# Three late groups of a two-layer pre-normalised multiply: whole float32 matmuls, and two residuals on GpSimd

**Profiler page.** How to read it: one execution, slowest core, us unless ns; L and a number is a source line. 1 busy time by engine, 2 the same in 40 slices (tenths; PEclk the granted TensorE clock), 3 DMA queues, 4 the chain that set the end, 5 groups by cost and what they waited for, 6 DMA issues and landing times.

```text
span 139.2 us, 2222 instructions; the slowest of 8 cores (133.5 to 139.5 us)
## 1 busy us (share of the span) xinstructions
PE 116.6 (84%) x672; PEld 107.3 (77%) x672; DVE 117.2 (84%) x301; ACT 102.1 (73%) x153; POOL 100.2 (72%) x53
## 2 busy tenths in 40 slices
PE   5953999379979797998998899889998889979850
PEld 4733799389978796987987889888987789877740
DVE  1256939975699759999999999999999999999992
ACT  3255969899689997998998979779447973564400
POOL 2006073799777949798799999799999679999000
PEclk9995599955599959999999999999999999999996
DMA  3999999999300400310340040044400005345454
GB/s 99 224 296 284 311 342 350 330 318 314 119 0 0 169 0 0 134 40 0 145 196 0 0 170 4 2 169 177 169 0 0 2 16 202 144 173 218 203 216 188
DMA packets 5339, 19.93 MB, mean 143 GB/s; under 512 B 848, under 2 KB 848, under 8 KB 5328
## 3 DMA queue, kind: packets, MB, share of 16 engines
q1 hardware_dynamic: 5328, 19.80, 40.5%
HBM read 10.36 MB, written 9.44 MB: 142 GB/s over the span
## 4 chain that ended last, share of the span: by engine, by line
DVE 55%; PE 22%; issue 10%; DMA 6%; POOL 3%; SPq 1%; DVEq 0%; POOLq 0%
DVE z_ps L526 30%; DVE x_sb L534 17%; PE z_ps L412 9%; DMA b_in<-b 6%; PE s_ps L400 5%; PE z_ps L419 4%; PE stat_ps L382 2%; POOL x_lo L351 2%; DVE w_sum L445 1%; DVE mean_w L485 1%; DVE stat_ps L479 1%; POOL x_hi L340 1%; DVE squared_mean L470 1%; DVE beta L508 1%; PE stat_ps L384 1%
## 5 line engine op out<-in xcount | busy, mean ns | idle before, releaser
L351 POOL TENSOR_TENSOR x_lo<-x_sb,x_hi 128x1152 fp32r<-128x1152 f32 x31 | 82.7, 2676 | 21.8 <-ACT x_hi L267 13.2
L526 DVE SCALAR_TENSOR_TENSOR z_ps<-z_ps,beta,s_sb 128x576 f32<-128x576 f32 x64 | 52.3, 818 | 8.3 <-PE z_ps L412 7.7
L298 ACT ACTIVATE s_sb<-s_ps,s_bias,inv_var 128x1152 f32<-128x1152 f32 x32 | 41.8, 1307 | 18.6 <-PE s_ps L400 9.9
L534 DVE TENSOR_TENSOR x_sb<-z_ps,x_sb 128x576 f32<-128x576 f32 x64 | 48.2, 754 | 1.1
L412 PE MATMUL z_ps<-x_hi,wt_hi 128*128 128x288 f32 x128 | 30.8, 323 | 8.5 <-DVE x_sb L534 8.4
L281 ACT ACTIVATE act_junk<-x_sb 128x1152 bf16<-128x1152 f32 x31 | 35.7, 1153 | 1.5 <-DMA x_sb<-x 1.5
L412 PEld LDWEIGHTS z_ps<-x_hi,wt_hi 128*128 128x128 f32 x128 | 22.1, 197 | 13.4 <-issue 13.1
L412 PE MATMUL z_ps<-x_hi,wt_lo 128*128 128x288 f32 x128 | 28.0, 301 | 0.0
L412 PE MATMUL z_ps<-x_lo,wt_hi 128*128 128x288 f32 x128 | 28.0, 301 | 0.0
L400 PE MATMUL s_ps<-x_hi,ones 128*128 128x384 f32 x96 | 23.8, 359 | 2.2 <-DVE x_lo L544 1.2
L400 PE MATMUL s_ps<-x_lo,ones 128*128 128x384 f32 x96 | 23.4, 354 | 0.0
(11 more groups left out here) (46 smaller groups left out, 63.4 us busy)
## 6 DMA issues: line engine op xcount, KB each, us to landing
x_sb<-x SPq DMA_DIRECT2D x16, 576.0 KB, 16.4
out<-x_sb SPq DMA_DIRECT2D x15, 576.0 KB, 2.9
w_in<-w SPq DMA_DIRECT2D x2, 448.0 KB, 8.1
out<-x_sb SPq DMA_DIRECT2D x2, 288.0 KB, 2.1
b_in<-b SPq DMA_DIRECT2D x2, 3.5 KB, 9.6
```

The source lines that it names most:

```text
L298: nc.scalar.activation(s_sb[:, p % S_RING].rearrange("p (k n) -> p k n", k=S_BANKS), s_ps[:, :, 0:S_COLS], ACT.Identity, scale=inv_var[:, ...
L351: nc.gpsimd.tensor_tensor(x_lo[:, p % LO_RING], x_sb[:, g], hi_of(layer, g).bitcast(F32), ALU.subtract).then_inc(lo_ready, 1)
L526: nc.vector.scalar_tensor_tensor(out=z, in0=z, scalar=beta[:, column:column + 1], in1=unit_of(s_sb[:, p % S_RING], a), op0=ALU.add, op1=AL ...
L534: nc.vector.tensor_tensor(xs, z, xs, ALU.add).then_inc(added, 1)
```

**Old kernel.**

| what | value |
|---|---|
| time, median of 3 runs | 142.63 us (142.19 to 144.15) |
| span of the profiled execution, core 3 | 139.2 us |
| spans of the 8 cores | 133.5 to 139.5 us |
| VectorE (DVE) busy | 117.2 us, 84% |
| TensorE (PE) busy | 116.6 us, 84% |
| ScalarE (ACT) busy | 102.1 us, 73% |
| GpSimd (POOL) busy | 100.2 us, 72% |
| chain that ended last | DVE 55%, PE 22%, issue 10%, DMA 6% |

**Computes.**

```python
def _gn(v, G=32, eps=1e-5):          # v is (4, 128, 192, 192): 32 groups along the last axis
    B_, H_, W_, C_ = v.shape
    g = v.reshape(B_, H_, W_, G, C_ // G)
    m = jnp.mean(g, axis=(1, 2, 4), keepdims=True)
    s = jnp.var(g, axis=(1, 2, 4), keepdims=True)
    return ((g - m) / jnp.sqrt(s + eps)).reshape(v.shape)

# one layer's convolution, K = 7 taps, O = 128
kern = jnp.einsum('bchw,fc->bfhw', x, kernel_w) + kernel_b[None, :, None, None]
kern = kern.reshape(B, O, K, H, W)
out = jnp.einsum('bchw,bokhw->bohw', x, kern)

x = x + layer_0(_gn(x))
x = x + layer_1(_gn(x))
```

**Modification.** In layer 1, groups 11, 13 and 15 (slots 27, 29 and 31) are no longer split. TensorE multiplies x itself in float32: three matmuls for the channel sums with a float32 matrix of ones, and two for each unit's products. For groups 11 and 13 VectorE writes the product of s and z to SBUF instead of PSUM, and GpSimd adds it to x two jobs later in its own order; the next slot's products then wait only for the multiply. The high part of group 14 moves from ScalarE to GpSimd. One more constant is set at the start.

```diff
-HI1_ON_ACT = (14,)
+HI1_ON_ACT = ()
+UNSPLIT = (11, 13, 15)
+POOL_ADDS = (11, 13)
+Y_RING = 2
...
+        y_sb = sb("y_sb", [C, Y_RING, N])
...
+        whole_ones = sb("whole_ones", [C, C])
...
+        def wait_z_free(e, p, a):
+
+            if p >= 0 and on_pool(p):
+                e.wait_ge(y_ready, UNITS * p + a + 1)
+            elif p >= 0:
+                e.wait_ge(added, added_count(p, a))
...
+            def add_on_pool(p):
+                g = jobs[p][1]
+                for a in range(UNITS):
+                    pool.wait_ge(y_ready, UNITS * p + a + 1)
+                    part = slice(UNIT * a, UNIT * (a + 1))
+                    nc.gpsimd.tensor_tensor(x_sb[:, g, part], x_sb[:, g, part], y_sb[:, POOL_ADDS.index(g) % Y_RING, part],
+                                            ALU.add).then_inc(pool_added, 1)
...
-                if ahead < len(jobs) and jobs[ahead][0] == 1 and jobs[ahead][1] not in HI1_ON_ACT:
+                if ahead < len(jobs) and jobs[ahead][0] == 1 and not unsplit(ahead):
...
-                if p == 0:
+                if p > 1 and on_pool(p - 2):
+                    add_on_pool(p - 2)
+                if p == 0 or unsplit(p):
                     continue
...
             def channel_sums(p):
                 layer, g = jobs[p]
+                if unsplit(p):
+                    pe.wait_ge(added, added_count(slot[0, g], 1))
+                    wait(pe, s_ready, p)
+                    for k in range(S_BANKS):
+                        mm = nc.tensor.matmul(s_ps[:, k, 0:S_COLS], whole_ones[:], x_sb[:, g, S_COLS * k:S_COLS * (k + 1)],
+                                              start=True, stop=True)
+                    mm.then_inc(sums_ready, 1)
+                    return
...
-                wait(pe, added, UNITS * (p - 1) + a + 1)
+                wait_z_free(pe, p - 1, a)
+                if unsplit(p):
+                    for k in range(Z_BANKS):
+                        mm = nc.tensor.matmul(z_ps[:, a, k, 0:Z_COLS], wt1[:], unit_of(x_sb[:, g], a)[:, k], start=True,
+                                              stop=True)
+                    mm.then_inc(prod_ready, 1)
+                    return
...
-                z = z_ps[:, a, :, 0:Z_COLS]
-                nc.vector.scalar_tensor_tensor(out=z, in0=z, scalar=beta[:, column:column + 1],
+                z = to = z_ps[:, a, :, 0:Z_COLS]
+                if on_pool(p):
+                    to = unit_of(y_sb[:, POOL_ADDS.index(g) % Y_RING], a)
+                nc.vector.scalar_tensor_tensor(out=to, in0=z, scalar=beta[:, column:column + 1],
...
+            nc.vector.memset(whole_ones[:], 1.0).then_inc(consts_ready, 1)
...
-                    add(p, a)
+                    if not on_pool(p):
+                        add(p, a)
```

More of the change, by code:

```diff
@@ L194, in build @@
         added = sem("added")
+        pool_added = sem("pool_added")
         stat_ready = sem("stat_ready")
@@ L218, in wait_hi @@
             if layer == 1 and g not in HI1_ON_ACT:
-                e.wait_ge(hi1_ready, g + 1 - sum(i < g for i in HI1_ON_ACT))
+                e.wait_ge(hi1_ready, g + 1 - sum(i < g for i in UNSPLIT))
             else:
@@ L226, in wait_hi_free, with unsplit, on_pool, added_count @@
                 e.wait_ge(prod_ready, UNITS * (slot[layer, g - HI_RING[layer]] + 1))
+        def unsplit(p):
+            layer, g = jobs[p]
+            return layer == 1 and g in UNSPLIT
+        def on_pool(p):
+            layer, g = jobs[p]
+            return layer == 1 and g in POOL_ADDS
+        def added_count(p, a):
+            return sum(1 if a == 0 and q == p else UNITS for q in range(p + 1) if not on_pool(q))
+        def lo_count(p):
+            return sum(not unsplit(q) for q in range(1, p + 1))
+        def wait_z_free(e, p, a):
[3 more added lines that the diff above has]
+                e.wait_ge(added, added_count(p, a))
         def unit_of(tile, a):
@@ L247, in _ @@
             for g in range(GROUPS - 1):
-                sp.wait_ge(added, UNITS * (slot[1, g] + 1))
+                if g in POOL_ADDS:
+                    sp.wait_ge(pool_added, UNITS * (POOL_ADDS.index(g) + 1))
+                else:
+                    sp.wait_ge(added, added_count(slot[1, g], 1))
                 sp.dma_start(out[g], x_sb[:, g]).then_inc(stored, 16)
@@ L252, in _ @@
                 part = slice(UNIT * a, UNIT * (a + 1))
-                sp.wait_ge(added, UNITS * slot[1, last] + a + 1)
+                sp.wait_ge(added, added_count(slot[1, last], a))
                 sp.dma_start(out[last][:, part], x_sb[:, last, part]).then_inc(stored, 16)
@@ L269, in split_hi @@
                 else:
-                    act.wait_ge(added, UNITS * (slot[0, g] + 1))
+                    act.wait_ge(added, added_count(slot[0, g], 1))
                     nc.scalar.activation(hi_of(1, g), x_sb[:, g], ACT.Copy).then_inc(hi_ready, 1)
@@ L332, in _ @@
                                     pattern=[[-1, C]], channel_multiplier=1).then_inc(ident_ready, 1)
+            def add_on_pool(p):
[5 more added lines that the diff above has]
+                                            ALU.add).then_inc(pool_added, 1)
             for p, (layer, g) in enumerate(jobs):
                 ahead = p + 1
-                if ahead < len(jobs) and jobs[ahead][0] == 1 and jobs[ahead][1] not in HI1_ON_ACT:
+                if ahead < len(jobs) and jobs[ahead][0] == 1 and not unsplit(ahead):
                     nxt = jobs[ahead][1]
-                    pool.wait_ge(added, UNITS * (slot[0, nxt] + 1))
+                    pool.wait_ge(added, added_count(slot[0, nxt], 1))
                     wait_hi_free(pool, 1, nxt)
@@ L392, in channel_sums @@
                 else:
-                    pe.wait_ge(lo_ready, p)
+                    pe.wait_ge(lo_ready, lo_count(p))
                 wait_hi(pe, layer, g)
@@ L419, in warm_up @@
                     nc.tensor.matmul(z_ps[:, 1, 1], ones[:, 0:C], ones[:], start=True, stop=True)
-            pe.wait_ge(consts_ready, 2)
+            pe.wait_ge(consts_ready, 3)
             warm_up(WARM_UP[0])
```

**Predicted.** TensorE and VectorE were taken as nearly tied in slots 24 to 31. TensorE's 4 us, less 1.5 us slack and 1 us from earlier products, plus 0.5 us for GpSimd's order, left about 2 us: 144.6 us, range 142.4 to 146.6.

**Outcome.** New time over old: 1.0074, so slower.

The changed kernel takes 142.88 us (median of 6 runs, 142.36 to 143.37) against 142.05 us for the kernel before (median of 6 runs, the first three among them): ratio 1.0074, 95% interval 1.0040 to 1.0108, so about 1.05 us slower (0.0074 x 142.05), with 0.6 to 1.5 us inside the interval. The ratio is taken over fast runs alone, those in which neither half of the chip ran slower than the other at a lower granted clock, so it is not the quotient of the two medians.

What follows compares the result with a forecast made beforehand.

Steps and rivals of the forecast that it cites:

- The price of a float32 matmul: Unsplit groups on TensorE: four products of high and low halves, channel sums 2.0 us for 1.06, a unit's products 1.0 for 0.8.
- TensorE becomes the limit: Slots 26, 28 and 30: each long channel sum precedes unit 1's products and holds VectorE's multiply; removed VectorE work mostly becomes waiting.
- GpSimd's order: Slot 30: GpSimd makes the low part only after its first residual, adding 0.5 us.
- The sum for the last slots: Slots 24 to 31: 4 us, less 1.5 us and 1 us, plus 0.5 us, leave about 2 us.
- 4 us of TensorE work: Three unsplit groups in layer 1: 1.3 us more TensorE work for each, about 4 us.
- 1.5 of slack: TensorE has about 0.3 us of slack in a slot, some 1.5 us over five slots, taken off the loss.
- 1 of earlier products: Products after a group added on GpSimd start earlier, taking 1 us off the loss.
- the step from those slots to the time: The change acts in slots 24 to 31 alone, so their loss of about 2 us gives 144.6 us.

**Why the prediction was right in the last slots and too high in the time.**

**What the forecast said.** 144.6 us, about 2 us more than 142.63 us. Measured: 142.88 us against 142.05 us, 1.05 us more by the ratio 1.0074 (1.0040 to 1.0108). The loss comes from the last eight slots (slots 24 to 31 of the 32 jobs), which take 26.24 us for 24.30, 1.94 us more on every core, as float32 channel sums on TensorE hold VectorE up. The direction, and these slots as the place of the loss, were right; the forecast of the time was 1.7 us too high, as it put everything outside these slots at nothing.

**The price of a float32 matmul: right.** It was taken as four products of high and low halves, channel sums of 2.0 us for 1.06 and a unit's products of 1.0 us for 0.8. The six records of a channel sum take 2.10 us, one of them 0.487, so the starts are (2.10 - 0.487)/5 = 0.323 us apart and a channel sum holds TensorE for 6 x 0.323 = 1.94 us. The four records of a unit's products are (1.13 - 0.41)/3 = 0.24 us apart, 0.96 us in all. In the same slots the split form's matmuls of 384 columns start (0.69 - 0.34)/2 = 0.18 us apart, with the granted clock at 1.00 in both kernels, which is the 2.4 GHz level. A float32 record thus takes 1.8 times a split matmul, and a float32 matmul, two records, about 3.7 times, which fits four passes for one with a small fixed part in each. The Trainium skill, "FP8 and Floating Point Precision", section "TensorE Precision Notes", says "True FP32: 4 passes through PE array (H*H + H*L + L*H + L*L)"; the trace agrees, with two records of 0.323 us against 0.18 us for 384 columns.

**TensorE becomes the limit: right, and the main cause.** The long channel sum stands in TensorE's order ahead of the products of the slot's second half (unit 1) and holds VectorE's multiply. VectorE waits 4.4 us for TensorE in the last slots, where it waited not at all before. In all its idle time there grew from 0.72 to 4.97 us, by 4.25 us, while the four additions that left it took only 2.31 us out of its busy time (23.58 to 21.27 us); the difference is the 1.94 us. With the three channel sums over half of their columns (0.97 us each, about the length of the split form's 1.06; the sums of the other half are left out) the last eight slots fell from 26.24 to 24.67 us (24.30 before the change) and the time came down to that of the kernel before, ratio 0.9994 (0.9955 to 1.0034). Unsplitting the groups without moving any residual gave 26.85 us and ratio 1.0124.

**GpSimd's order: right, somewhat larger than said.** GpSimd makes the low part of x for slot 30 only after the first residual addition that was moved to it; 0.5 us was charged for that. TensorE waits 0.59 us for the low part, and with GpSimd's additions one job later the last slots took 25.47 us, 0.8 us less. The high part of group 14, which also moved to GpSimd, was not put back alone; in the trace GpSimd stands idle for 1.41 us between it and the first addition, so it held nothing up there. A GpSimd addition took 1.41 us, where 1.3 was estimated. The Trainium skill, "GPSIMD Engine Reference", section "4.1 Engine selection", calls GpSimd about twice as slow as VectorE for operations with two inputs; here it is 1.41 us against 0.75 us for the same 576 elements, though VectorE reads one of them from PSUM.

**The sum for the last slots: right in total, in part by luck.** 4 us of TensorE work, less 1.5 of slack and 1 of earlier products, plus 0.5, was put at about 2 us; the last eight slots grew by 1.94 us on every core. Each term was off by 0.3 to 0.5 us, and the errors cancelled. The added work is 3 x (0.88 + 2 x 0.16) = 3.6 us. Without the moved additions the slots grew by 2.55 us, so about 1.05 us of it was absorbed and not 1.5. The additions taken off VectorE gave back 26.85 - 25.47 = 1.38 us when the low part went first, and not 1. GpSimd's order cost 26.24 - 25.47 = 0.77 us, and not 0.5: 3.6 - 1.05 - 1.38 + 0.77 = 1.94.

**What failed: the step from those slots to the time.** The prediction said that the change acts in the last eight slots, and added its 2 us there to the median of three runs. Everything else was put at nothing without a reason, and two things were off. The base: the median of the kernel before is 142.05 us over six runs and 142.11 us over 26 others, not 142.63, which is 0.5 to 0.6 us of the 1.7. And outside the last eight slots the change gives time back: only 1.05 us of the 1.94 us arrives in the ratio. That shortfall is seen in other kernels as well, here as the change of the time by the ratio, less the change of the last eight slots:

| kernel | time | last eight slots | difference |
|---|---|---|---|
| whole change | +1.05 us | +1.94 us | -0.9 us |
| channel sums halved | -0.1 us | +0.37 us | -0.5 us |
| residuals one job later | +0.3 us | +1.17 us | -0.9 us |
| no residual on GpSimd | +1.8 us | +2.55 us | -0.8 us |
| kernel before with the added constant | -0.9 us | 0.00 us | -0.9 us |
| change without the constant | +1.5 us | +1.97 us | -0.5 us |
| sums halved and residuals later | -1.1 us | -1.02 us | -0.1 us |

The intervals of the times are 0.4 to 0.6 us wide to either side, so the rows don't differ from each other clearly, but all have the same sign. Two parts of it can be named.

The first is 0.26 us ahead of slot 24. The change sets one more constant at the start, and in every kernel with it VectorE's second multiply of slot 23 follows the addition before it 0.67 to 0.68 us after that one's start, on all eight cores. In the kernel before and in the change without the constant it follows after 0.92 to 0.95 us. With the constant alone the kernel before took 141.42 us, ratio 0.9938 (0.9899 to 0.9976).

The second is 0.28 us outside the recorded spans. The time of a run exceeds the longest of its eight spans by 1.78 us in the mean in each of these kernels, that without the constant among them, and by 2.06 us in the kernel before (1.75 to 2.55 over 43 runs).

The change of the last eight slots less these two parts lies inside the measured interval of every row: for the whole change it is 1.94 - 0.26 - 0.28 = 1.40 us, where 0.57 to 1.53 was measured. The last row is at its edge, with -1.56 us where -1.56 to -0.72 was measured. What is left, 0.35 us less to 0.4 us more, these runs don't resolve. Why the constant acts in slot 23, and what gives the 0.28 us, stays open.

**What to carry to other kernels.**

In this kernel, replacing an operand split into high and low parts by whole float32 saved the work of splitting on other engines and paid with TensorE time: for a channel sum of two terms it went from 1.06 to 1.94 us, for products of three terms only from about 0.8 to 0.96 us. So it was cheap for products and dear for sums. Where TensorE and another engine are tied, work should leave both or the moved work comes back as waiting. When work is moved to a third engine, look at what stands behind it in that engine's order: one job later was worth 0.8 us here. A gain or loss in the last slots can be read from the trace to 0.1 us, as all eight cores agree; a forecast of the median of a run needs more runs of the kernel before than three. Compare the slots that the change should leave alone as well: here one of them had become 0.26 us shorter.

**What was not expected.**

- One added constant of 128 x 128, set before the warm-up matmuls and used by nothing, went with a time 0.9 us lower (ratio 0.9938, 0.9899 to 0.9976), with the last eight slots unchanged at 24.30 us. It takes 0.26 us out of slot 23, about 108 us after it is set, at one VectorE multiply that waits for nothing the profile shows.
- The time of a run exceeds its longest span by 1.78 us in every changed kernel, within 0.1 us, but by 1.75 to 2.55 us (mean 2.06) in the kernel before.
- The two limits of the last slots hide each other: halving the channel sums took 1.6 us from the last eight slots, moving GpSimd's additions one job later 0.8 us, and both together 3.0 us (26.24 to 23.28).
